# Blocks cast in DRAM: slot order in memory and flat rows of 4096 elements

## The diff under test

The nine cast blocks are staged by the host in the order of their slot: each quarter is 128 rows of 2048 elements in place of two halves of 1024. `wb` has four quarters of 128 rows of 2048 in place of two halves of 4096. As both sides of a cast now lie in one order, it is written as 64 rows of 4096 elements in place of 256 rows of 1024. A read of `wb` still takes 128 rows of 2048 bfloat16, which now follow each other in memory.

```diff
-    wb = nc.dram_tensor("wb", [len(CAST), 2, 128, 4096], BF16, kind="Internal")
+    wb = nc.dram_tensor("wb", [len(CAST), 4, 128, 2048], BF16, kind="Internal")
...
+    def wflat(blk, q, x):
+        return wts.ap()[blk, q].rearrange("h p c -> (h p c)").rearrange(
+            "(r x) -> r x", x=x)
+
     def wbq(blk, q):
-        return wb.ap()[CAST.index(blk), q // 2, :,
-                       (q % 2) * 2048:(q % 2) * 2048 + 2048]
+        return wb.ap()[CAST.index(blk), q]
+
+    def wbflat(blk, q, x):
+        return wbq(blk, q).rearrange("p c -> (p c)").rearrange("(r x) -> r x", x=x)
...
         def cast(blocks):
             for blk in blocks:
                 for q in range(4):
-                    e.dma_start(two(wbq(blk, q)), wsrc(blk, q)).then_inc(s_cast, 16)
+                    e.dma_start(wbflat(blk, q, 4096), wflat(blk, q, 4096)
+                                ).then_inc(s_cast, 16)
...
-    w = f(w.reshape(NBLK, 4, 128, 2, 1024).transpose(0, 1, 3, 2, 4))
-    m = {"wts": w}
+    wt = f(w.reshape(NBLK, 4, 128, 2, 1024).transpose(0, 1, 3, 2, 4))
+    for blk in CAST:
+        wt[blk] = w[blk].reshape(4, 2, 128, 1024)
+    m = {"wts": wt}
```

More of the change, by code:

```diff
@@ L1650, in over_gpsimd @@
                     for q in range(4):
-                        e.dma_start(two(slot["B0"][:, q * 2048:(q + 1) * 2048]),
-                                    wsrc(blk, q)).then_inc(f_ld[q], 16)
+                        w = slot["B0"][:, q * 2048:(q + 1) * 2048]
+                        if blk in CAST:
+                            e.dma_start(w, wflat(blk, q, 2048)).then_inc(f_ld[q], 16)
+                        else:
+                            e.dma_start(two(w), wsrc(blk, q)).then_inc(f_ld[q], 16)
                 nb += 2 * len(tl)
@@ L1734, in ring @@
                     if what[0] in CAST:
-                        src, dst = wbq(what[0], 2 * what[1] + q), w
-                        e.dma_start(dst[:, q * 2048:(q + 1) * 2048],
-                                    src).then_inc(ld[q][0], 16)
+                        e.dma_start(w[:, q * 2048:(q + 1) * 2048],
+                                    wbq(what[0], 2 * what[1] + q)
+                                    ).then_inc(ld[q][0], 16)
                     else:
```

## What the kernel has to compute

```python
sq, sk = elu_plus_one(q), elu_plus_one(k)
kv = jnp.einsum('bhsd,bhse->bhde', sk, v)
attn = jnp.einsum('bhsd,bhde->bhse', sq, kv) / (norm[..., None] + EPS)
x = _layernorm(x + attn @ Wo.T)
...
h = x @ down_w + down_b
for k in range(TOP_K):
    for e, (w1, b1, w2, b2) in enumerate(expert_params):
        hm = h * mask[..., e:e + 1]
        acc = acc + (_gelu(_gelu(hm) @ w1 + b1) @ w2 + b2)
    out = out + acc * gate[..., k:k + 1]
out = out + 0.1 * (_gelu(_gelu(h) @ shared_w1 + shared_b1) @ shared_w2 + shared_b2)
out = out @ up_w + up_b + (_gelu(x) @ core_w + core_b)
x = _layernorm(x + out)
```

## Where the time went without the edit

| what | value |
|---|---|
| time, three runs | 1179.28, 1189.47, 1291.22 us (median 1189.47) |
| the profiled execution | 1175.46 us; span of its slowest core 1173.8 us |
| spans of the eight cores | 1160.0 to 1173.8 us, granted clock 0.962 to 0.973 |
| PE, DVE, ACT, POOL busy | 89%, 37%, 24%, 20% of the span |
| POOL's DMA queue | 78400 packets, 165.70 MB, 86.9% of 16 engines' span |
| SP's DMA queue | 20786 packets, 38.25 MB, 11.5% |
| HBM read and written | 310.61 MB and 46.40 MB |
| the casts, `wb` from `wts` | 36 DMAs of 512 KB, issued from 141.8 to 286.9 us |

### Profiler output for the unedited kernel

One profiled execution on the slowest core, in us unless ns is written; L12 is line 12 of the kernel. 1 busy time (PEld: TensorE's weight loads), 2 busy tenths in 40 slices (PEclk: granted clock), 3 DMA queues, 4 the chain that ended last, 5 costly groups with the idle time before them and its releaser, 6 DMA issues.

```text
span 1173.8 us, 19594 instructions; the slowest of 8 cores (1160.0 to 1173.8 us)
## 1 busy us (share of the span) xinstructions
PE 1048.9 (89%) x7106; PEld 585.4 (50%) x7106; DVE 434.0 (37%) x731; ACT 281.8 (24%) x487; POOL 234.3 (20%) x328
## 2 busy tenths in 40 slices
PE   5799998997999949979989978989899988897995
PEld 2344443432344313535667856654467766663442
DVE  0343434444567848410642121212212121112467
ACT  0110132432223315423632111111011111211234
POOL 7000320203001010062122221211122222235100
PEclk9999999998999979989999998999899998999998
DMA  9999999999999999768999999999999999998925
GB/s 149 168 179 164 155 181 135 131 117 149 144 174 138 148 167 169 124 188 142 168 168 179 171 185 167 180 188 215 184 233 234 195 201 220 221 208 274 196 88 200
DMA packets 99286, 205.29 MB, mean 175 GB/s; under 512 B 7601, under 2 KB 12465, under 8 KB 99186
## 3 DMA queue, kind: packets, MB, share of 16 engines
q0 software_dynamic: 78400, 165.70, 86.9%
q1 hardware_dynamic: 20786, 38.25, 11.5%
HBM read 310.61 MB, written 46.40 MB: 304 GB/s over the span
## 4 chain that ended last, share of the span: by engine, by line
PE 66%; DMA 23%; issue 3%; another core or an unknown queue 3%; DVE 2%; ACT 2%; POOL 1%; ACTq 0%; DVEq 0%; POOLq 0%; SPq 0%
PE bk L147 65%; DMA rC<-wts 11%; DMA rA<-x 4%; DMA ms<-x 3%; DMA rS<-wts 3%; DMA rE<-wts 2%; PE bk L823 1%; DVE rA L155 1%; ACT rC L151 1%; DVE rA L1416 0%; ACT ms L151 0%; ACT rB L151 0%; DVE ms L155 0%; POOL rC L1739 0%
## 5 line engine op out<-in xcount | busy, mean ns | idle before, releaser
L151 ACT ACTIVATE rC<-bk,sml 128x192 bf16<-128x192 f32 (+3 forms) x160 | 77.0, 483 | 377.6 <-PE bk L147 374.0
L147 PE MATMUL bk<-rC 128*128 128x512 bf16 (+5 forms) x928 | 155.1, 324 | 10.0 <-DMA rC<-wts 8.4
L147 PE MATMUL bk<-rD,rB 128*128 128x128 bf16 x2048 | 121.0, 221 | 10.5 <-DMA rD<-wts 8.6
L147 PEld LDWEIGHTS bk<-rD,rB 128*128 128x128 bf16 x2048 | 117.7, 99 | 16.5 <-issue 15.0
L147 PEld LDWEIGHTS bk<-rC 128*128 128x128 bf16 (+1 forms) x928 | 87.3, 99 | 71.9 <-issue 22.4
L155 DVE TENSOR_TENSOR rA<-rA,bk 128x512 f32<-128x512 f32 x64 | 43.8, 684 | 177.4 <-PE bk L147 177.4
L147 PE MATMUL bk<-rE,rC 128*128 128x512 bf16 (+1 forms) x424 | 95.6, 379 | 6.4 <-DMA rE<-wts 2.9
L147 PE MATMUL bk<-rC,rE 128*128 128x192 bf16 (+3 forms) x608 | 82.6, 293 | 4.8 <-DMA rE<-wts 4.7
L147 PE MATMUL bk<-rD,rA 128*128 128x512 bf16 x256 | 61.5, 391 | 19.0 <-DMA rA<-x 19.0
L147 PEld LDWEIGHTS bk<-rC,rE 128*128 128x128 bf16 x608 | 55.6, 98 | 28.9 <-issue 6.4
L147 PEld LDWEIGHTS bk<-rE,rC 128*128 128x128 bf16 (+1 forms) x424 | 41.2, 99 | 56.7 <-issue 12.2
(11 more groups left out here) (153 smaller groups left out, 1264.4 us busy)
## 6 DMA issues: line engine op xcount, KB each, us to landing
rE<-wts POOLq DMA_DIRECT2D x62, 512.0 KB
rC<-wts POOLq DMA_DIRECT2D x58, 512.0 KB, 22.9
wb<-wts POOLq DMA_DIRECT2D x36, 512.0 KB, 84.8
rD<-wts POOLq DMA_DIRECT2D x32, 512.0 KB, 21.9
rS<-wts POOLq DMA_DIRECT2D x30, 512.0 KB, 61.3
rA<-x POOLq DMA_DIRECT2D x16, 512.0 KB, 47.4
yd<-ms SPq DMA_DIRECT2D x16, 512.0 KB, 9.6
out<-rA SPq DMA_DIRECT2D x32, 256.0 KB, 2.7
```

The lines of the kernel that those rows point to most:

```text
L147: return e.matmul(o, lt, r, start=a, stop=z, skip_group_check=skip)
L151: return e.activation(o, i, f, **kw)
```

## Expected

The prediction took the kernel around the change to be bound by its DMA queues; 12 us off the wait for the first down-projection block, from runs near 1180 us, gave 1168 us, range 1146 to 1190 us.

## Measured

The kernel now needs 5.9% more time.

The changed kernel took 1245.87 us (median of four runs, 1244.85 to 1246.86) against 1184.38 us (median of four runs): 1.0592 times the kernel before, 95% interval 1.0547 to 1.0638. Every ratio in this document leaves out executions with cores held at a lower clock, such as the 1291.22 us of the kernel before, while the medians in us include them, so a ratio is not the quotient of the two medians beside it. The profiled execution of the changed kernel has a span of 1245.2 us against 1173.8 us, on the slowest core of each (7 and 3), so its 71.4 us more are there to be found.

What follows compares the result with a forecast made beforehand.

Steps and rivals of the forecast that it cites:

- packets counted as rows: In the casts: the change removes three of four descriptors per cast and writes rows of 8 KB in place of 2 KB.
- The stronger mechanism: In the x tiles' queue: packets wait behind cast packets four times as long, ten tiles lose 4 us each, about 1220 us.
- the tail: For the whole kernel: an end slower by over 2%, given a chance of 0.14.
- The expected gain in DMA time: Over 36 casts: at the loads' rate about 31 us of DMA time freed; half to two thirds expected, 15 to 20 us.
- The reads of the staged blocks: In reading the staged blocks: little changes, since their rows stay 4 KB.
- The wait of 16.7 us for the first down-projection block: At the down projection: its first block is queued behind the last casts; shortening this wait is what pays.
- the step from there to 12 us less: From the down projection's first-block wait: 12 us come off and carry to the end, as TensorE's progress frees later load slots.

## Looking back

### Why the prediction was wrong

**The sign, and the main cause.** Forecast were 1168 us (1146 to 1190) and a slightly faster kernel; measured were 1245.87 us, 5.9% slower. The cause is the size of the packets into which the casts fall. Rows that adjoin in both source and destination are joined: each engine's share of a cast became one packet that writes 32 KB (and a small one) in place of 16 that write 2 KB. The engines take one packet from each queue in turn (264 of POOL's queue and 265 of SP's from 200 to 240 us). So the queue of SP, which carries first the zeroing of `xg`, the buffer of the gathered rows, and then the tiles of x, got 0.24 MB in that stretch where it had 1.61 MB. The first tile of x came at 371.7 us in place of 289.0 us, VectorE waited 88.6 us for it, and TensorE stood still with it. Writing the casts in the same layout but in rows of 1024 elements that do not adjoin, 17 packets per engine and cast, brought the time back to 0.9959 of the kernel before, against 1.0592; that shows both that the packets did it and that the layout did not.

**The step that failed first: packets counted as rows.** The prediction said that the change removes three of four descriptors and writes 8 KB rows, and it put the cost of this to the other queue at nothing in its sum. The trace shows 32 packets per cast in place of 272, and not the 80 that 64 rows would make; with the rows of 4096 elements kept from adjoining there are 80. The size of the packet was thus 32 KB, and casts written as adjoining rows of 1024 elements gave 32 KB too. The Trainium skill, "DMA: Bandwidth & Descriptors", section "SWDGE vs HWDGE vs iDMA", gives for a packet "≤4096 B preferably, ≤64 descriptors"; the trace here has packets eight times that preferred size, and the measurement decides.

**The stronger mechanism was weighed as the tail.** The prediction named it: SP's rows wait behind cast packets four times as long, ten tiles of x lose 4 us each, about 1220 us, with a chance of 0.14. The packets were sixteen times as long. With casts of 8 KB packets, the size that it had in mind, the kernel took 1219.37 us, but that is luck in part: the kernel before took 1190.58 us beside it, so 2.33%, some 28 us, were lost and not 40. Only the x tiles were priced, at a landing twice as long. The landing went from 15.7 to 73.8 us, and the tiles were not first in their queue: 38 zeroing writes of 128 KB were put into it ahead of them, issued until 286.5 us in place of 210.5 us and landed by 346.5 us in place of 245.8 us. With these moved behind the x tiles and the large packets kept the kernel took 1217.06 us, 1.0175 of before, and VectorE still waited 59.6 us for tiles of x in place of 10.4 us. So the backlog is a large part of the loss and the x tiles' own slow passage another; the ratios give the backlog some 70%, the traces some 40%.

**The expected gain in DMA time was partly there, and SP's queue paid for it.** It was taken that a cast of 512 KB takes 4.1 us at 129 GB/s, and that flat rows bring this toward the 164 GB/s of the loads and free 15 to 20 us. But the 129 GB/s counted what SP's queue moved beside the casts: from 200 to 240 us before the change POOL's queue moved 3.70 MB, 92 GB/s. With nothing in SP's queue casts of 2 KB packets moved 100 GB/s (248 to 258 us of the kernel before) and casts of 32 KB packets 117 GB/s. So the casts by themselves became faster, not as fast as the loads, and the last of them landed at 380.6 us in place of 419.9 us. From the landing of the first cast to that of the last (179.4 to 380.6 us, before 181.0 to 419.9 us), however, all queues together moved 128 GB/s in place of 143: what the casts gained was less than what SP's queue lost.

**What held, and what was near by luck.** The reads of the staged blocks did not matter, as forecast: the time behind 447 us before and 520 us after is 726.7 and 725.1 us. The wait of 16.7 us for the first down-projection block did vanish, but not as forecast: TensorE, 92.0 us late by then, came when the casts were long done. With the casts in rows of 2048 elements that do not adjoin, 4 KB packets, the kernel took 1172.75 us, 0.9894 of before, near the forecast of 1168. There the casts ended 16.2 us earlier and this wait was gone, much as the prediction had it, though all queues together moved no more (142 GB/s against 143, by the same measure). But the step from there to 12 us less was not confirmed: the second half of the down projection began its long run at 449.04 us against 447.08 us before, because VectorE waited 30.4 us for tiles of x in place of 10.4 us. What made that kernel 1% faster is open.

### What to carry to other kernels

When two queues share the DMA engines, ask how large one packet of each is: here each small row of one queue was served against one packet of the other, 265 against 264, whatever their sizes. Count the packets on the page, before and after, since rows that adjoin on both sides may be joined; a permuted order of rows kept them apart here with no change in layout. And look at everything that is ahead of the critical transfer in its own queue, even if nobody waits for it yet.

### What the runs showed of the hardware that was not expected

- A cast between two contiguous regions of DRAM went out as one data packet of 32 KB written per engine whether the program wrote rows of 4096 or of 1024 elements: 69760 packets in POOL's queue in both.
- SP's queue, when it was hardly served, stopped its issuer: one issue of a zeroing write lasted 57.7 us in the kernel after (11.5 us at most before), and the x tiles, which nothing else held, were issued 27 us later.
- Larger packets made the casts only a little faster: with SP's queue silent 117 GB/s written in packets of 32 KB and 100 GB/s in packets of 2 KB (one stretch of 10 us), against 164 GB/s where float32 weights were loaded into SBUF. With 4 KB packets beside a busy SP queue, 4.94 MB went in 40 us by both queues together, 124 GB/s; with 2 KB packets 5.26 MB, 132 GB/s.
